# The first attention layer in two sweeps over its heads, with part of the dense work behind it done inside the layer

## The edit

The 32 units of the first attention are taken in another order: first the first two units (4 and 8 iterations) of all eight head pairs, 96 iterations, and then the last two units (12 and 16 iterations) of all eight, 224 iterations. The keys of the first half of the sequence stay in blocks of their own. Each projection group is one burst of eight matmuls at one even iteration, evicted by VectorE; `pF` is free for the next group once it is evicted. The sums of the squares no longer go through `pF`: for two query units and two key blocks at a time, 16 matmuls of two columns sum the squares with the queries on the partitions, in the row-sum bank `pL`; a maximum, a product with the identity, one matmul with ones and another maximum give the shifts for two units. There are 15 such steps.

In the second sweep the output projection of the first eight of 16 token tiles is made beside the attention (`y`, two bursts of nine matmuls for each tile), as its rows are then complete; VectorE copies it out of `pF` and normalises it with two passes over 1024 float32 elements, and ScalarE makes its reciprocal deviation. Six more bursts (`b`) make three of the 16 tiles of node 0's base projection. The dense section "l" behind the attention has 8 `y` and 13 `pq` tiles instead of 16 and 16.

```diff
+    l_units = [("l", h, qt) for pair in ((0, 1), (2, 3)) for h in range(8) for qt in pair]
+    secs = {"l": (l_units, [(u, p) for u in l_units for p in range(4 * u[2] + 4)])}
...
-    HEAD_GROUPS = [("k", 0), ("q", 2), ("k", 1), ("q", 3), ("k", 2), ("k", 3), ("q", 4), ("q", 5)]
+    FAR = 96
+    Y_FAR = 8
 
     def l_groups():
 
-        out, last = [], 0
+        out = []
+        for h in range(1, 9):
+            at = 12 * (h - 1)
+            b, hh = (0, h) if h < 8 else (2, 0)
+            if h > 1:
+                out += [(("k", hh, b), at - 6), (("k", hh, b + 1), at - 2)]
+            out += [(("q", hh, b), at), (("q", hh, b + 1), at + 4)]
         for h in range(8):
-            for n, (kind, b) in enumerate(HEAD_GROUPS):
-                if h == 7 and (kind == "k" or b >= 4):
-                    continue
-                what = ("k", h + 1, b) if kind == "k" else ("q", h + b // 4, b % 4)
-                out.append((what, 40 * h + 5 * n))
+            at = FAR + 28 * h
+            if h < 7:
+                out += [(("k", h + 1, 2), at), (("k", h + 1, 3), at + 4),
+                        (("q", h + 1, 2), at + 6), (("q", h + 1, 3), at + 12),
+                        (("y", h, 0), at + 16), (("y", h, 1), at + 20)]
+            else:
+                out += [(("y", h, 0), at), (("y", h, 1), at + 4)]
+                out += [(what, at + off) for what, off in zip(base_groups, (6, 10, 12, 16, 18, 22))]
+        return out
...
+    base_groups = [("b", 7, 0), ("b", 7, 1), ("b", 7, 2), ("b", 7, 3), ("b", 4, 0), ("b", 4, 1)]
+    base_tiles = [14, 15, 8]
+
+    def l_norms():
+
+        out = {}
+        for h in range(1, 9):
+            out[12 * (h - 1) + 7] = (0, h) if h < 8 else (2, 0)
+        for h in range(1, 8):
+            out[FAR + 28 * (h - 1) + 15] = (2, h)
         return out
...
+    rest = [i for i in range(16) if i not in base_tiles]
+    dense["l"] = ([("pq", i) for i in rest[:6]] + [("y", i) for i in range(Y_FAR, 16)] +
+                  [("pq", i) for i in rest[6:]] + node_head(0))
...
+    def k_block(h, b):
+
+        if b < 2:
+            return (kh if h < 4 else att)[:, (h % 4) * 1024 + b * QW:(h % 4) * 1024 + (b + 1) * QW]
+        return sl(1, 4 * T + (h % 2) * 1024 + (b - 2) * QW, QW)
+
+    def l_square(kind, b):
+
+        if kind == "k":
+            return sl(1, 7 * T + 512 + (b % 2) * QW, QW)
+        return sqb[:, (b % 2) * QW:(b % 2 + 1) * QW]
+
+    norm_diag = sl(1, 7 * T, 384)
+    y_raw = slf(1, 5 * T // 2, 1024)
+
+    def y_tile_at(b):
+
+        return sl(1, 6 * T + b * 1024, 1024)
+
+    group_done = {"q": qev, "k": kev, "y": yev, "b": bse}
...
-                for at in (i - 0, i - 1, i - 3,):
-                    if at not in starts:
-                        continue
-                    kind, h, b = starts[at]
-                    key = ("l", h, b)
-                    if i == at:
-                        earlier = [w for w, a in l_groups() if a < at]
-                        if not earlier:
-                            wait_tile(t, last_in(sec, 3))
-                        elif earlier[-1][0] == "q":
-                            t.wait_ge(qnx.sem, qnx[("l", earlier[-1][1], earlier[-1][2])])
-                        else:
-                            t.wait_ge(knx.sem, knx[("l", earlier[-1][1], earlier[-1][2])])
-                    c0, c1 = {0: (0, 4), 1: (4, 8), 3: (0, 0)}[i - at]
-                    if kind == "q":
-                        if i == at + 3:
-                            t.wait_ge(qsq.sem, qsq[key])
-                            qnm.tell(t.matmul(pF, blk[:, :], sqb[:, 0:QW], start=True, stop=True), key)
-                            continue
-                        m = q_group("l", h, b, pF, c0, c1)
-                        if c1 == 8:
-                            qmm.tell(m, key)
-                    else:
-                        if i == at + 3:
-                            t.wait_ge(ksq.sem, ksq[key])
-                            knm.tell(t.matmul(pF, blk[:, :], sqb[:, QW:2 * QW], start=True, stop=True), key)
-                            continue
-                        m = k_group("l", h, b, pF, c0, c1)
-                        if c1 == 8:
-                            kmm.tell(m, key)
+                if i not in starts:
+                    return
+                n_th = starts[i]
+                kind, h, b = groups_l[n_th][0]
+                key = ("l", h, b)
+                if n_th == 0:
+                    wait_tile(t, last_in(sec, 3))
+                else:
+                    k0, h0, b0 = groups_l[n_th - 1][0]
+                    t.wait_ge(group_done[k0].sem, group_done[k0][("l", h0, b0)])
+                if kind == "q":
+                    qmm.tell(q_group("l", h, b, pF), key)
+                elif kind == "k":
+                    kmm.tell(k_group("l", h, b, pF), key)
+                elif kind == "y":
+                    if key == ("l", 0, 0):
+                        t.wait_ge(wl["u"].sem, wl["u"][("aWo", 3)])
+                        t.wait_ge(idv.sem, idv["rows"])
+                        t.wait_ge(ctx.sem, ctx[("l", 7, 1)])
+                    for kc in range(8):
+                        t.matmul(pF, fch(CTX, kc, h * 128, 128), wt("u", kc, b * 512, 512),
+                                 start=(kc == 0), stop=False)
+                    ymm.tell(t.matmul(pF, ones_sq[0:33, :], borow[:, b * 512:(b + 1) * 512],
+                                      start=False, stop=True), key)
+                else:
+                    if (kind, h, b) == base_groups[0]:
+                        t.wait_ge(wl["v"].sem, wl["v"][("We0", 3)])
+                    for kc in range(8):
+                        m = t.matmul(pF, wt("v", kc, h * 128, 128), fch(XN, kc, b * QW, QW),
+                                     start=(kc == 0), stop=(kc == 7))
+                    bsm.tell(m, key)
...
+            def norm_products(i):
+
+                b, h = norms[i]
+                u = seq[i][0]
+                t.wait_ge(lnf.sem, lnf[before_unit(u)])
+                todo = []
+                if ("l", h, b) in ksq.at:
+                    t.wait_ge(ksq.sem, ksq[("l", h, b + 1)])
+                    todo += [(l_square("k", b), 0), (l_square("k", b + 1), 8)]
+                t.wait_ge(qsq.sem, qsq[("l", h, b + 1)])
+                todo += [(l_square("q", b), 16), (l_square("q", b + 1), 24)]
+                for sq, c0 in todo:
+                    for j in range(4):
+                        m = t.matmul(pL[:, c0 + 2 * j:c0 + 2 * j + 2], sq[:, j * 128:(j + 1) * 128], blk[:, 63:65],
+                                     start=True, stop=True)
+                nmm.tell(m, (b, h))
+
+            def norm_spread(i):
+
+                b, h = norms[i]
+                c0 = 0 if ("l", h, b) in ksq.at else 128
+                t.wait_ge(nxd.sem, nxd[(b, h)])
+                nsm.tell(t.matmul(pL[:, 128 + c0:512], ones_sq[:, :], norm_diag[:, c0:384],
+                                  start=True, stop=True), (b, h))
```

In the same iteration loop of TensorE, behind the score matmuls and the portion:

```diff
                 if i >= 0:
                     portion(i)
+                if i in norms:
+                    norm_products(i)
+                if i - 2 in norms:
+                    norm_spread(i - 2)
```

On VectorE a group's eviction and squares come two iterations after its start, as before; the y tile is handled so:

```diff
+                elif kind == "y":
+                    g = y_raw[:, b * QW:(b + 1) * QW]
...
+                    yev.tell(v.tensor_copy(g, pF), key)
+                    v.wait_ge(yev.sem, yev[key])
+                    chained(v.bn_stats(ln_st[:, b * 6:b * 6 + 6], g))
...
+            def y_norm(tc):
...
+                chained(v.scalar_tensor_tensor(y_raw, y_raw, ln_mv[:, 2 * tc:2 * tc + 1], gam,
+                                               ALU.subtract, ALU.mult))
...
+                lny.tell(v.scalar_tensor_tensor(y_tile_at(tc % 2), y_raw, ln_rs[:, tc:tc + 1], bet,
+                                                ALU.mult, ALU.add), tc)
...
-                if i >= 4 and i - 4 in starts:
-                    kind, h, b = starts[i - 4]
-                    if kind == "q":
-                        q_length(("l", h, b))
-                    else:
-                        k_length(("l", h, b), h, b)
-                if 0 <= i - 6 < n and i - 6 in ends:
-                    finish(ends[i - 6])
+                if i - 1 in norms:
+                    norm_maxima(*norms[i - 1])
+                if i - 3 in norms:
+                    norm_guards(*norms[i - 3])
+                if i - 5 in ends:
+                    finish(ends[i - 5])
+                if i - 6 in y_ends:
+                    y_norm(y_ends[i - 6])
```

More of the change, by code:

```diff
@@ L151, in section @@
         units = [(tag, h, qt) for h in range(n_heads) for qt in range(4)]
-        seq = [(u, p) for u in units for p in range(iters(u[2]))]
+        seq = [(u, p) for u in units for p in range(iters)]
         return units, seq
-    secs = {"l": section("l", 8, lambda qt: 4 * qt + 4)}
+    l_units = [("l", h, qt) for pair in ((0, 1), (2, 3)) for h in range(8) for qt in pair]
```

(51 more changed lines are left out.)

116 lines of the change are left out of this document (74 added, 42 removed).

## The computation

```python
xn = layernorm(x)                                  # x: 8 x 2048 x 1024, one batch element for each core
# first layer: causal attention, 16 heads of width 64
q, k, v = (split_heads(xn @ W + b) for W, b in ((Wq, bq), (Wk, bk), (Wv, bv)))
att = softmax(where(causal, q @ k.T / 8, -inf))
y = (att @ v) @ Wo + bo
s = layernorm(y) * gamma + beta
# second part: six nodes; each has three source nodes, and attention (8 heads of width 128, not causal)
for c in range(6):
    q = ew[c, 0] * (nodes[c - 1] @ We[eq] + be[eq])   # for c = 0 the source is xn
    k = ew[c, 1] * (nodes[ik] @ We[ek] + be[ek]);  v = ew[c, 2] * (nodes[iv] @ We[ev] + be[ev])
    nodes[c] = act_w[c] * mha(q, k, v, Wq[c], Wk[c], Wv[c], Wo[c]) + q
out = x + s * silu(layernorm(nodes[5]))
```

## Baseline

| what | value |
|---|---|
| median of 3 executions | 4120.86 us (4120.28 to 4268.68) |
| the profiled execution | 4121.21 us, span of its slowest core 4119.7 us |
| spans of the eight cores | 4115.1 to 4119.7 us, granted clock 0.992 to 0.993 |
| PE busy | 3900.5 us (95%) |
| ACT busy | 2610.7 us (63%) |
| DVE busy | 2254.7 us (55%) |
| first score matmul of the first attention, last one | 122.3 us, 538.1 us |

### Its profile

One profiled execution on the slowest core, in us unless ns is written; L12 is line 12 of the kernel. 1 busy time (PEld: TensorE's weight loads), 2 busy tenths in 40 slices (PEclk: granted clock), 3 DMA queues, 4 the chain that ended last, 5 costly groups with the idle time before them and its releaser, 6 DMA issues.

```text
span 4119.7 us, 69128 instructions; the slowest of 8 cores (4115.1 to 4119.7 us)
## 1 busy us (share of the span) xinstructions
PE 3900.5 (95%) x20317; PEld 1718.1 (42%) x20317; DVE 2254.7 (55%) x4640; ACT 2610.7 (63%) x2961; POOL 125.1 (3%) x177
## 2 busy tenths in 40 slices
PE   6888899999999999999999999999999999999996
PEld 3222234444444444444444444444444443444433
DVE  4567641666623666425666236665246664256666
ACT  3678843888805889216889008886128893149995
POOL 1000000000000000000000000000000000000001
PEclk9999999999999999999999999999999999999998
DMA  7300115213144012354031353031250041400416
GB/s 149 42 1 1 22 44 87 32 16 52 32 81 61 18 24 38 85 85 66 16 56 27 103 67 48 17 51 27 62 82 15 19 89 33 87 11 6 81 33 103
DMA packets 188759, 202.73 MB, mean 49 GB/s; under 512 B 131718, under 2 KB 131894, under 8 KB 187704
## 3 DMA queue, kind: packets, MB, share of 16 engines
q0 software_dynamic: 47824, 99.63, 16.9%
q1 hardware_dynamic: 140352, 98.59, 10.4%
q10 hardware_dynamic: 232, 0.10, 0.0%
HBM read 234.98 MB, written 62.91 MB: 72 GB/s over the span
## 4 chain that ended last, share of the span: by engine, by line
PE 77%; issue 10%; ACT 8%; DVE 3%; DMA 1%; ACTq 0%; DVEq 0%; POOL 0%; POOLq 0%
PE pt L623 15%; PE pt L826 13%; PE pt L597 11%; PE pt L844 11%; PE pt L525 9%; PE pt L533 6%; ACT att L1093 5%; PE pt L932 3%; PE pt L630 3%; PE pt L695 1%; ACT lnt L1049 1%; PE pt L718 1%; ACT slots L1093 1%; DMA wu<-aWv 1%; PE pt L860 1%
## 5 line engine op out<-in xcount | busy, mean ns | idle before, releaser
L1093 ACT ACTIVATE att<-pt,negM 128x1024 bf16<-128x1024 f32 x1536 | 1647.2, 1114 | 446.0 <-PE pt L826 236.7
L826 PE MATMUL pt<-qh,kh 128*128 128x512 bf16 x3072 | 912.3, 379 | 59.7 <-ACT att L1093 55.4
L844 PE MATMUL pt<-att,slots 128*128 128x512 bf16 x3072 | 912.9, 379 | 4.3 <-ACT att L1093 2.5
L1488 DVE TENSOR_TENSOR tre<-att 128x1024 bf16<-128x1024 bf16 x768 | 528.6, 688 | 252.5 <-ACT att L1093 231.9
L826 PEld LDWEIGHTS pt<-qh,kh 128*128 128x128 bf16 x3072 | 283.1, 97 | 466.0 <-issue 168.2
L525 PE MATMUL pt<-slots,wx 128*128 128x512 bf16 x1792 | 460.9, 380 | 2.2 <-DVE stat L1369 1.1
L1491 DVE TENSOR_TENSOR tre<-tre 128x1024 bf16<-128x1024 bf16 x576 | 398.7, 692 | 61.8 <-DVE tre L1488 2.3
L844 PEld LDWEIGHTS pt<-att,slots 128*128 128x128 bf16 x3072 | 276.3, 97 | 297.5 <-issue 12.4
L533 PE MATMUL pt<-slots,ksl 128*128 128x512 bf16 x1536 | 390.7, 378 | 0.0
L1026 ACT ACTIVATE slots<-pt,beT 128x1024 bf16<-128x1024 f32 x56 | 62.5, 1115 | 509.3 <-PE pt L623 509.3
L1093 ACT ACTIVATE slots<-pt,negM 128x1024 bf16<-128x1024 f32 (+1 forms) x320 | 297.6, 986 | 89.8 <-PE pt L695 73.4
(11 more groups left out here) (180 smaller groups left out, 3445.5 us busy)
## 6 DMA issues: line engine op xcount, KB each, us to landing
slots<-n_sp SPq DMA_DIRECT2D x40, 512.0 KB, 14.3
wv<-fWe POOLq DMA_DIRECT2D x24, 512.0 KB, 18.8
wx<-fWq POOLq DMA_DIRECT2D x24, 512.0 KB, 8.8
wu<-fWv POOLq DMA_DIRECT2D x24, 512.0 KB, 14.8
wu<-fWo POOLq DMA_DIRECT2D x24, 512.0 KB, 10.6
n_sp<-slots SPq DMA_DIRECT2D x24, 512.0 KB, 2.6
wek_sp<-fWe POOLq DMA_DIRECT2D x5, 2048.0 KB, 30.3
wv<-fWk POOLq DMA_DIRECT2D x20, 512.0 KB, 8.8
```

Source lines behind the costliest of these rows:

```text
L826: m = t.matmul(out[:, r * 512:(r + 1) * 512], kh[:, hb * T + kc * 128:hb * T + (kc + 1) * 128], qbuf(u), start=True, stop=True)
L844: m = t.matmul(pO[ui % 2], sl(Aof[tag], kc * 1024 + h * 128, 128), a[:, r * 512:(r + 1) * 512], start=(kc == 0), stop=(kc == 15))
L1093: exd.tell(s.activation(a, src, AF.Exp, bias=negM[:, nm:nm + 1], scale=0.125 if tag == "l" else 1.0), (u, p))
L1488: trd.tell(v.tensor_tensor(part if k else whole, tile(i - 1), tile(i), ALU.add), seq[i])
```

## A guess before measuring

The prediction took TensorE to bound the dense section and neither engine fully the attention. From 4121 us it took 42 us off the dense section and about 6 us off the attention: about 4073 us, range 4030 to 4122.

## On the chip

The kernel now needs 0.84% more time.

The changed kernel is slower: its time is 1.0084 times that of the kernel before, with a 95% interval of 1.0054 to 1.0114. The middle of eight executions is 4167.14 us, but in some executions of most kernels here some cores run at a lower granted clock than the others and take longer, and where this does not happen the kernel takes 4149.95 to 4153.57 us, beside 4118.49 to 4120.86 us before. So it takes about 4152 us, some 32 us more. The profiled execution has a span of 4150.4 us on its slowest core, against 4119.7 us. That is 30.7 us more, where 48 us less were forecast.

The account below looks back on a forecast made before the run.

Parts of the forecast that it names:

- The dense section, 42 us saved: Dense section behind the first attention: 192 matmuls at 0.221 us leave it, 42 us saved for sure.
- The attention, a few microseconds shorter: First attention: stays within some 10 us of its length, likelier shorter; about 6 us saved in the sum.
- The first term: Norms in the attention: 23.1 us of waits and 13 us of matmuls go; 240 short, 15 wide matmuls add 10 us.
- The second term: Room in the attention: ScalarE's 83 us of gaps take in most of TensorE's added work of about 40 us.
- The third: Matmul price on TensorE: 0.221 us each, from 679 matmuls in 150 us of the dense section.
- ScalarE's gaps of 83 us: Attention: these gaps can take in most, but not all, of about 40 us more TensorE work.
- set the pace of the second sweep: Attention: TensorE sets the pace in the first sweep, where four bursts fall into twelve iterations; ScalarE in the second.
- VectorE's work in the attention: Attention: VectorE gets about 20 us more on 276.19 us, which it can carry.
- The strongest way to the other side: Attention: bursts and norm steps stall the exponentials; it grows by 40 us and 25 us of new waits, to about 4144 us.

## Review

### Why the prediction was wrong

The prediction said 4073 us; the kernel takes about 4152 us, and the ratio to the kernel before is 1.0084 (1.0054 to 1.0114).

**The main cause: the new norm steps.** The shift of the exponential is now made in 15 steps on the row-sum bank, each of which goes from TensorE to VectorE, back to TensorE and back to VectorE. With these 15 steps left out, and the shift a constant, the changed kernel took 4105.24 us instead of about 4152: they cost about 47 us. With its own norms left out, the kernel before fell by only some 6 us (ratio 0.9986). The difference, 41 us, is more than the whole loss of 32 us; without its norm steps the change is a gain of about 10 us (4105 against 4115 us).

**The dense section, 42 us saved: right.** Eight y tiles and three pq tiles left it. The program outside the attention became 43 us shorter in the profiled executions (30.7 us more in all, less the 74 us by which the attention grew).

**The attention, a few microseconds shorter: wrong, it grew by 74 us, from 416 to 490 us.** This is the step that failed, in three terms of its sum. Priced by the runs, the attention has 47 us from the new norm steps and 34 us from the moved work, less 6 us of the old norms: 75 us, where 74 were measured. Each price was taken by itself, so this sum shows that nothing large is left over, not that the prices are independent.

The first term was the norms. The prediction took off 23 us of waits for squares and 13 us of wide matmuls of the old scheme, and put the new one in as work alone, 10 us for 240 short and 15 wide matmuls. But the work and waits of the old scheme weren't worth 36 us, since taking its norms out gave back 6 us: TensorE then waited 63.9 us for exponentials in the attention, where it had waited 36.6, and its clock there was 0.95 instead of 0.97. And the new one's price was not its work, which is near what was put in (in one step 0.57 us for the short matmuls and 0.32 us for the wide one, some 13 us for 15 steps): in the first sweep TensorE stood idle for 13.3 us ahead of eight of the 15 wide matmuls (the one with ones, which spreads the maxima), as it takes its matmuls in order and VectorE was still at a key sum, two maxima and three products with the identity; a burst at half the clock followed (3.55 us instead of 1.90). With this wide matmul one iteration later that idle was gone and the time fell by some 15 us, all of it in the first sweep; the burst at that place took 1.90 us again, but now ScalarE waited 22.5 us for the shifts. The chain is too long for a head pair of twelve iterations. In the second sweep the norm steps cost about as much (24 us: 314.5 against 290.8 us without them), of which 9 us are direct waits of TensorE and most of the rest can be the clock.

The second term was the room for the moved work, told below. The third was the price of a matmul. Every matmul was put in at 0.221 us, the price at the upper clock. In the attention of the changed kernel the granted clock was 0.93, where it had been 0.97: a light stretch (TensorE busy 1.91 of 4 us) was followed by a burst of eight that took 3.55 us instead of 1.90. Four extra matmuls in each even iteration without a burst, 320 in all, brought the clock of the sweeps from 0.91 and 0.93 to 0.98 and 1.00 and made the kernel about 16 us faster, to 4135.63 us. The Trainium skill, page "TensorE: Matmul & The Clock Gate", section "A second HAM failure mode: psum-queue depth-cycling", describes for another kernel, one that cycles through PSUM banks, short idle spells between groups of matmuls that make the clock go down and up again, at a cost in throughput; this trace agrees, with the stretch at 0.53 directly behind the light one and 1.00 on either side. This term overlaps with the norms: without the norm steps the clock of the second sweep was 0.99, though its stretches without a burst were still there. So the norm steps tip it. An estimate from the granted clocks of the slowest cores: the clock was short by 0.09 over the 175.0 us of the first sweep and by 0.07 over the 314.5 us of the second, 38 us together; without the norm steps it was short by 0.07 over 153.0 us and by 0.01 over 290.8 us, 14 us. So about half of the 47 us went with the clock and the rest was waits and work; no run took one away and kept the other.

**ScalarE's gaps of 83 us take in most of the moved work: wrong.** With the moved work put back into the dense section the kernel took 4160.08 us, 8 us more. The moved work cost about 34 us beside the attention instead of 42 us behind it. That is a gain, but a fifth of the 42 us that the dense section saved: four fifths of the moved work lengthened the attention. ScalarE's gaps weren't free time of TensorE; most of them ended with a score matmul, so TensorE was what they waited for. TensorE's own idle time was 68 us of the 410 before, and it was not used up: in the changed attention it was 88 us of 489.5. Nor did ScalarE set the pace of the second sweep, as had been expected: it was busy for 226.91 of 314.5 us. VectorE's work in the attention rose from about 282 to 299 us, which it carried, as forecast.

**The strongest way to the other side** was named as stalls of bursts and norm steps, at 4144 us. That is the way it went, and nearly the time, yet the stated range ended at 4122 us, short of it. Nothing in the sum had a line for the latency of the norm step, though the diff shows the changes between engines.

**Bursts of eight:** they were not the main cause. With each burst cut in two halves the kernel took 4142.15 us, some 10 us less (one execution, without an interval), with the waits for the norms still in it. The gain was in the second sweep (301.0 us against 314.5, clock 0.98 against 0.93); how much of it is the burst's length and how much the clock stays open.

### What to carry to other kernels

A step that goes back and forth between two in-order engines is priced by its latency and by how many iterations lie between its start and its use, not by its busy time; write down for each engine what stands ahead of each of its parts. When its start is fixed, moving its middle moves a part of the wait instead of removing it: in this kernel 13.3 us of TensorE's became 22.5 us of ScalarE's, and about 15 of the 47 us came back. Idle time of an engine that waits for TensorE is no room for more work on TensorE. And where TensorE isn't full, look at the granted clock in stretches of a few microseconds: gathering work into fewer, larger bursts can cost time, as it did here.

### What was not expected of the hardware

Added work made the kernel faster: 320 matmuls of 512 columns, which are some 70 us of TensorE at the 0.221 us that one cost in the dense section, lowered the time by 16 us, as the granted clock of the second sweep rose from 0.93 to 1.00. The reverse showed too: with the moved work taken out of the second sweep, its clock fell from 0.93 to 0.88. And the clock could be at its lower level for a single burst (3.38 or 3.55 us instead of 1.90), with the upper level around it; TensorE had been half busy before such a burst, 1.91 or 2.04 of 4 us, with no idle spell longer than 1.71 and 1.27 us. Nor does a light stretch always have this effect: in the run without norm steps TensorE waited 0.70 and 1.27 us for exponentials shortly ahead of a y burst at 322.75 us, and seven of its matmuls took 1.67 us, the time of the upper clock; TensorE had been busy for 1.63 of the 3.70 us before it. What decides was not found out.
